# A graph layer with LayerNorm: A transposed by the host instead of on TensorE, and a first stage in eight PSUM banks

### What is the reference?

```python
def adjacent_mat(adj):
    adj = adj + jnp.eye(adj.shape[0], dtype=adj.dtype)
    deg = jnp.sum(adj, axis=1)
    dinv = jnp.where(deg > 0, deg ** (-0.5), 0.0).astype(adj.dtype)
    return dinv[:, None] * adj * dinv[None, :]

h = jnp.maximum(_layernorm(x, axis=-1), 0.0)     # (x - mean) / sqrt(var + 1e-5)
M = adjacent_mat((adj + adj.T) * 0.5)
out = x + adj @ (M @ h)
```

### What does the change do?

The host hands over A.T beside A, both padded below with repeated tail rows so that the packed tail (a further block Y of 96 rows) is loaded rather than copied on the chip. Both are loaded in whole blocks of rows, A into a window S of six blocks and A.T into AT. GpSimd adds 2I on the diagonal, one VectorE instruction adds the row of A.T and sums it, and the transposes, their copies and the copies of tail rows are gone. Stage one holds eight blocks of columns in all eight banks, stage two makes three, stage three eleven; the ring has three slots, each a row of head and rest. Mean, variance and Relu of x are three passes of ScalarE and one small multiply, in place of VectorE's statistics. The number of products is as before. The core of the diff:

```diff
-def graph_layer(nc: bass.Bass, x: bass.AP, A: bass.AP, out: bass.AP):
+def graph_layer(nc: bass.Bass, x: bass.AP, A: bass.AP, AT_in: bass.AP, out: bass.AP):
...
+    LO = 8
+    LOC = LO * P
+    HIC = N - LOC
+    SECOND = [*range(LO, NB - 2), NB - 1, NB - 2]
+    AROWS = 6
+    XBUFS = 3
+    SLOTS = 3
     EPS = 1e-5
     TINY = 1.1754943508222875e-38
+    FIRST_CUTS = ((0, 512), (512, LOC), (LOC, N))
...
-            def load_x(m):
-            for n in range(NB - 1):
+            def fetch_x(b):
+                r = rows_of(b)
+                if b >= XBUFS:
+                    sp.wait_ge(xr_ready, b - XBUFS + 1)
+                sp.dma_start(x_in[0:r, b % XBUFS, :], x[b * P:b * P + r, :]).then_inc(load_x[b], 16)
+            fetch_x(0)
+            for j, (c0, c1) in enumerate(FIRST_CUTS):
+                sp.dma_start(AT[:, 0, c0:c1], AT_in[0:P, c0:c1]).then_inc(load_first[j], 16)
+                sp.dma_start(S[:, 0, c0:c1], A[0:P, c0:c1]).then_inc(load_first[j], 16)
+            for b in range(1, NB + 1):
+                r = rows_of(b)
+                fetch_x(b)
+                sp.dma_start(AT[0:r, b, :], AT_in[b * P:b * P + r, :]).then_inc(load_row[b - 1], 16)
+                if b >= AROWS:
+                    sp.wait_ge(rests, b - AROWS + 1)
+                    sp.wait_ge(hi_copied, b - AROWS + 1)
+                sp.dma_start(S[0:r, b % AROWS, :], A[b * P:b * P + r, :]).then_inc(load_row[b - 1], 16)
...
-            def add_columns(n, groups):
+            def powers(b):
+                r = rows_of(b)
+                pool.wait_ge(squares_ready, b + 1)
+                nc.gpsimd.tensor_scalar(base[0:r, b, 0:1], squares[0:r, b:b + 1], 1.0 / D, EPS,
+                                        ALU.mult, ALU.add).then_inc(var_ready, 1)
+                pool.wait_ge(var_ready, b + 1)
+                pool.wait_ge(degree_ready, b + 1)
+                nc.gpsimd.tensor_tensor(power[0:r, b, :], base[0:r, b, :], neg_half[0:r, :],
                                         ALU.pow).then_inc(power_ready, 1)
...
-            def store_row(n, _, q, a, b):
-            def store_column(n, _, q, a, b):
-            def head_lo(n):
+            def x_moments(b):
+                r = rows_of(b)
+                if b >= XBUFS:
+                    act.wait_ge(g_ready, b - XBUFS + 1)
+                act.wait_ge(load_x[b], 16)
+                nc.scalar.activation(xr[0:r, b % XBUFS, :], x_in[0:r, b % XBUFS, :], ACT.Copy,
+                                     accum_out=x_sum[0:r, b:b + 1]).then_inc(x_summed, 1)
+                act.wait_ge(x_summed, b + 1)
+                nc.scalar.mul(minus_mean[0:r, b:b + 1], x_sum[0:r, b:b + 1], -1.0 / D).then_inc(mean_ready, 1)
+            def x_centre(b):
+                r = rows_of(b)
+                act.wait_ge(mean_ready, b + 1)
+                nc.scalar.activation(xr[0:r, b % XBUFS, :], x_in[0:r, b % XBUFS, :], ACT.Square,
+                                     bias=minus_mean[0:r, b:b + 1],
+                                     accum_out=squares[0:r, b:b + 1]).then_inc(squares_ready, 1)
+                act.wait_ge(squares_ready, b + 1)
+                nc.scalar.activation(xr[0:r, b % XBUFS, :], x_in[0:r, b % XBUFS, :], ACT.Relu,
+                                     bias=minus_mean[0:r, b:b + 1]).then_inc(xr_ready, 1)
+            def head_row(k):
+                wait_slot(act, k)
+                act.wait_ge(row_summed, k + 3)
+                nc.scalar.copy(ring[:, k % SLOTS, 0, 0:LOC], S[:, k % AROWS, 0:LOC]).then_inc(heads, 1)
+            def copy_hi(b):
+                r = rows_of(b)
+                act.wait_ge(row_summed, b + 3)
+                nc.scalar.copy(S_hi[0:r, b, :], S[0:r, b % AROWS, LOC:N]).then_inc(hi_copied, 1)
+            def scale_g(b):
+                r = rows_of(b)
+                act.wait_ge(scale_ready, b + 1)
+                act.wait_ge(xr_ready, b + 1)
+                nc.scalar.activation(g[0:r, min(b, FULL), b - min(b, FULL), :], xr[0:r, b % XBUFS, :], ACT.Copy,
+                                     scale=g_scale[0:r, b:b + 1]).then_inc(g_head, 1)
...
+            x_moments(0)
+            x_centre(0)
+            head_row(0)
+            scale_g(0)
+            copy_hi(0)
+            x_moments(1)
+            x_centre(1)
+            for n in range(1, FULL):
+                head_row(n)
+                copy_hi(n)
+                x_moments(n + 1)
+                scale_g(n)
+                x_centre(n + 1)
+            head_row(X)
+            copy_hi(X)
+            x_moments(Y)
+            x_centre(Y)
+            scale_g(X)
+            copy_hi(Y)
+            scale_g(Y)
+            act.wait_ge(hi_copied, NB + 1)
+            head_column(C_SECOND)
+            head_column(C_SECOND + 1)
+            act.wait_ge(rests, FULL + 1)
+            act.wait_ge(g_ready, NB + 1)
             for i in range(LO):
+                act.wait_ge(bank_done, i + 1)
                 z_evac(i, bank[i])
...
-            def statistics(n):
-            def mean_and_variance(n):
+            def add_rows(b):
+                r = rows_of(b)
+                dve.wait_ge(load_row[b - 1], 32)
+                dve.wait_ge(diag_added, b + 1)
+                nc.vector.scalar_tensor_tensor(out=S[0:r, b % AROWS, :], in0=S[0:r, b % AROWS, :], scalar=1.0,
+                                               in1=AT[0:r, b, :], op0=ALU.mult, op1=ALU.add,
+                                               accum_out=row_sum[0:r, b:b + 1]).then_inc(row_summed, 1)
+                dve.wait_ge(row_summed, b + 3)
...
+            def scales(b):
+                r = rows_of(b)
+                dve.wait_ge(power_ready, b + 1)
+                nc.vector.scalar_tensor_tensor(out=d_scale[0:r, b:b + 1], in0=row_sum[0:r, b:b + 1], scalar=0.0,
+                                               in1=power[0:r, b, 1:2], op0=ALU.is_gt, op1=ALU.mult
+                                               ).then_inc(d_ready, 1)
+                dve.wait_ge(d_ready, b + 1)
+                nc.vector.tensor_scalar(g_scale[0:r, b:b + 1], d_scale[0:r, b:b + 1], 0.5, power[0:r, b, 0:1],
+                                        ALU.mult, ALU.mult).then_inc(scale_ready, 1)
+            def rest_row(k):
+                dve.wait_ge(heads, k + 1)
+                nc.vector.tensor_tensor(ring[:, k % SLOTS, 1, 0:LOC], S[:, k % AROWS, 0:LOC],
+                                        ring[:, k % SLOTS, 0, 0:LOC].bitcast(f32), ALU.subtract).then_inc(rests, 1)
...
+            def tail_g(b):
+                r = rows_of(b)
+                part = b - X
+                dve.wait_ge(g_head, b + 1)
+                dve.wait_ge(scale_ready, b + 1)
+                nc.vector.tensor_scalar(xr[0:r, b % XBUFS, :], xr[0:r, b % XBUFS, :], g_scale[0:r, b:b + 1],
+                                        dup_rows[0:r, :], ALU.mult, ALU.mult).then_inc(g_scaled, 1)
+                dve.wait_ge(g_scaled, part + 1)
+                nc.vector.scalar_tensor_tensor(out=g[0:r, FULL, part, :], in0=g[0:r, FULL, part, :].bitcast(f32),
+                                               scalar=head_sign[0:r, :], in1=xr[0:r, b % XBUFS, :],
+                                               op0=ALU.mult, op1=ALU.add).then_inc(g_ready, 1)
...
+            degree(0)
+            rest_row(0)
+            scales(0)
             rest_g(0)
+            for n in range(1, FULL):
+                add_rows(n)
+                degree(n)
+                if n > 1:
+                    rest_g(n - 1)
+                rest_row(n)
+                scales(n)
+            add_rows(X)
+            degree(X)
+            rest_g(FULL - 1)
+            add_rows(Y)
+            degree(Y)
+            rest_tail_row()
+            scales(X)
+            scales(Y)
+            tail_g(X)
+            tail_g(Y)
+            dve.wait_ge(hi_copied, NB + 1)
+            rest_column(C_SECOND)
+            rest_column(C_SECOND + 1)
             for i in range(LO):
                 z_rest(i, bank[i], i + 1)
...
-            def transpose_for_row(n, _, q, a, b):
-            def transpose_for_column(n, _, q, a, b):
             def step(k):
+                pe.wait_ge(heads, k + 1)
+                pe.wait_ge(g_head, k + 1)
+                for parts in ((0, 0), (1, 0), (0, 1)):
+                    if parts == (1, 0):
+                        pe.wait_ge(rests, k + 1)
+                    if parts == (0, 1):
+                        pe.wait_ge(g_ready, k + 1)
+                    for i in range(LO):
+                        last = product(bank[i][:, :], k, i * P, P, g[:, k], P, parts, k == 0 and parts == (0, 0),
+                                       False)
+                last.then_inc(chunk_used, 1)
+            def tail_step():
+                pe.wait_ge(rests, X + 1)
+                pe.wait_ge(g_ready, NB + 1)
+                for i in range(LO):
+                    product(bank[i][:, :], X, i * P, P, g[:, FULL], P, (0, 0), False, False)
```

(233 more changed lines are left out.)

546 lines of the change are left out of this document (124 added, 422 removed).

### What does the profiler show before the change?

One profiled execution on the slowest core, in us unless ns is written; L12 is line 12 of the kernel. 1 busy time (PEld: TensorE's weight loads), 2 busy tenths in 40 slices (PEclk: granted clock), 3 DMA queues, 4 the chain that ended last, 5 costly groups with the idle time before them and its releaser, 6 DMA issues.

```text
span 195.8 us, 2568 instructions
## 1 busy us (share of the span) xinstructions
PE 182.5 (93%) x825; PEld 145.0 (74%) x825; DVE 100.6 (51%) x245; ACT 70.4 (36%) x152; POOL 34.4 (18%) x55
## 2 busy tenths in 40 slices
PE   1885999799999999999999999999999999999992
PEld 1683887568777788888767888888888888888761
DVE  0579889889999975672243220643243243242101
ACT  2772555656457552842323321311311311311000
POOL 1375666656333120000000000000000000000000
PEclk9999699999999999999999999999999999999998
DMA  6999937123310026100000187110110110111011
GB/s 183 332 343 271 331 100 218 49 55 92 112 54 33 0 71 153 45 0 0 0 3 0 31 302 264 55 54 0 54 54 0 54 54 0 54 54 48 5 54 31
DMA packets 13838, 17.67 MB, mean 90 GB/s; under 512 B 1145, under 2 KB 7747, under 8 KB 13829
## 3 DMA queue, kind: packets, MB, share of 16 engines
q1 hardware_dynamic: 13829, 17.56, 28.9%
HBM read 12.88 MB, written 2.77 MB: 80 GB/s over the span
## 4 chain that ended last, share of the span: by engine, by line
PE 66%; DVE 2%; POOL 0%; issue 0%; POOLq 0%
PE bank L750 66%; DVE ring L558 0%; DVE g L576 0%; POOL power L348 0%; DVE y_out L687 0%; DVE xr L513 0%; DVE g_scale L569 0%; DVE positive L545 0%; DVE degree L543 0%; DVE base L546 0%; PE bank L723 0%; DVE base L506 0%; POOLq L332 0%; POOLq L347 0%
## 5 line engine op out<-in xcount | busy, mean ns | idle before, releaser
L750 PE MATMUL bank<-g,ring 128*128 128x512 f32 (+1 forms) x352 | 87.9, 402 | 0.2 <-DVE g L576 0.2
L750 PE MATMUL bank<-z,ring 128*128 128x512 f32 (+1 forms) x352 | 80.8, 391 | 0.0
L750 PEld LDWEIGHTS bank<-z,ring 128*128 128x128 f32 (+1 forms) x352 | 64.7, 184 | 15.9
L750 PEld LDWEIGHTS bank<-g,ring 128*128 128x128 f32 (+1 forms) x352 | 63.2, 185 | 16.3 <-issue 2.0
L586 DVE TENSOR_TENSOR ring<-AT,ring 128x768 fp32r<-128x768 f32 (+3 forms) x22 | 17.5, 799 | 52.8 <-ACT ring L424 44.3
L424 ACT CAST ring<-AT 128x768 fp32r (+5 forms) x22 | 16.7, 759 | 61.4 <-PE bank L750 61.4
L340 POOL TENSOR_TENSOR A_lo<-A_lo,AT 128x128 f32<-128x128 f32 (+3 forms) x26 | 18.0, 715 | 10.7 <-PE bank L723 6.6
L723 PE MATMUL bank<-ident,A_lo 128*128 128x128 f32 (+1 forms) x51 | 11.5, 337 | 5.3 <-ACT AT L364 3.8
L416 ACT ACTIVATE g<-xr,g_scale 128x512 fp32r<-128x512 f32 (+1 forms) x12 | 8.6, 723 | 18.4 <-DVE g_scale L569 18.4
L723 PEld LDWEIGHTS bank<-ident,A_lo 128*128 128x128 f32 (+1 forms) x51 | 8.3, 181 | 9.0 <-ACT AT L364 5.5
L348 POOL TENSOR_TENSOR power<-base,neg_half 128x2 f32<-128x2 f32 (+1 forms) x11 | 10.7, 972 | 20.6 <-DVE base L546 19.0
(11 more groups left out here) (44 smaller groups left out, 83.8 us busy)
## 6 DMA issues: line engine op xcount, KB each, us to landing
x_in<-in_x_dram SPq DMA_DIRECT2D x10, 256.0 KB, 2.8
x_res<-in_x_dram SPq DMA_DIRECT2D x1, 2560.0 KB
out_dram<-y_out SPq DMA_DIRECT2D x10, 256.0 KB
A_hi<-in_adj_dram SPq DMA_DIRECT2D x7, 293.0 KB, 5.1
A_lo<-in_adj_dram SPq DMA_DIRECT2D x8, 256.0 KB, 6.0
A_lo<-in_adj_dram SPq DMA_DIRECT2D x2, 320.0 KB, 4.3
A_lo<-in_adj_dram SPq DMA_DIRECT2D x1, 384.0 KB, 3.3
A_lo<-in_adj_dram SPq DMA_DIRECT2D x2, 192.0 KB, 5.9
```

Source lines behind the costliest of these rows:

```text
L750: return nc.tensor.matmul(dst, stationary, rhs[0:r, parts[1], :], start=first, stop=final)
```

### How long did it take before?

| what | value |
| --- | --- |
| time, median of 3 (lowest, highest) | 196.93 us (196.55, 197.51) |
| span of the profiled execution | 195.8 us |
| TensorE busy, products and transposes | 182.5 us, 93% of the span, 825 matmuls |
| VectorE, ScalarE, GpSimd busy | 100.6, 70.4, 34.4 us |
| products on g (L750), busy | 87.9 us, 352 |
| products on z (L750), busy | 80.8 us, 352 |
| transposes (L723 and L739), busy | 20.0 us, 91 |
| DMA moved | 17.67 MB |

### What did the forecast say?

ScalarE was to pace stage one, barely, at about 5.7 us a row; first product 11.5, tenth step ends 69.4, tail 77.6, products 181.3, last sum and store 3.6: span 184.9, plus 1.1 and 1 for clock: 187 us, range 183 to 195.

### Did it help?

The edit saved 7.9% of the run time.

The changed kernel takes 181.41 us (180.69 to 181.94) against 197.06 us, a ratio of 0.9206 (95% interval 0.9179 to 0.9233): 15.6 us less, more than was forecast. The span went from 195.8 to 180.2 us. In one and the same run the time is about 1.7 us above the span (181.94 and 180.2 us in the profiled one); 1.1 us is the distance from the span of the profiled execution to the median of the times, and it is 1.2 us here.

The account below looks back on a forecast made before the run.

Parts of the forecast that it names:

- the first 64 us: Stretch before the unbroken run of 559 products from 64.03 us; the only place the change was expected to win time.
- the number of products and their pace: On TensorE: at least 704 products in either kernel, 0.229 us each, 161.4 us, left alone by the change.
- the 91 transposes: TensorE work before 64 us, 20.0 us of busy time, expected to go together with the copies out of PSUM.
- the feed of the changed kernel: Loads 4.9 us, VectorE 4.6, ScalarE 5.6 per block of rows; ScalarE sets the pace at about 5.7, against 5.5 a step.
- four passes over x: ScalarE's work on x for each block of rows, forecast at 0.725 us a pass.
- the small ones and hand-offs: ScalarE's short instructions and hand-offs between engines for each block of rows, forecast at about 1.2 us.
- the second step: Second 24-product step of TensorE, forecast to start 6.8 us after the first product at 11.5 us.
- along the rows: Steps up to the tenth, paced by ScalarE at about 5.7 us; the tenth forecast to start at 63.9 us.
- the tail: After the tenth step: two blocks of x through ScalarE and VectorE, a 4.5 us gap, then 16 products ending at 77.6.
- the first z: A forecast gap of 1 us on TensorE after the tail's products, ahead of the last 96 and 352 products.
- 1 us for the clock: Added to the sum because gaps in TensorE's work may cost clock, as at 0.83 from 20 to 30 us.
- 0.7 us of start: Concerns the first product, forecast at 11.5 us: first row landed at about 7.5, then add, head, power, scale and g.

### Why the time fell further than forecast

The direction and the place were right: nothing but the first 64 us could give time, and the number of products and their pace behind it stayed. Two steps failed, a reading of where the gain lay and a term of the sum.

The first took the 91 transposes, 20.0 us of TensorE's busy time, for what the change could win. The count itself was short, as the kernel before has 121; two groups on the same lines were left out (us busy, mean ns, idle before):

```profile
L739 PE MATMUL bank<-ident,A_lo 128*128 128x128 f32 x15 | 3.9, 362 | 4.3 <-DMA A_lo<-in_adj_dram 4.3
L723 PE MATMUL bank<-ident,A_hi 128*128 128x128 f32 (+2 forms) x15 | 2.7, 257 | 0.0
```

Nor do such lengths add up, since matmuls overlap: TensorE as a whole was busy for 182.5 us before and 164.4 after. Above all, the time of the transposes was no limit in the kernel before, though TensorE read 9.0 to 10.0 us busy in every 10 us from 20 to 70. With each group of transposes replaced by one cheap product TensorE was busy 6.1 us less, and the kernel took 196.48 us beside 196.91. Stage one was paced by the feed of rows, the way of a row through loads, adds, head, scale and g over four engines. With the transposes and the copies out of PSUM taken out of the kernel before, the g of the ninth row still started 48.7 us after that of the first, beside 48.9 with them (that kernel took 208.01 us, but through a late load of its own, for which TensorE waited 10.0 us further on). With VectorE lightened as well, and the late load out of the way, it was 44.7 us, and the kernel took 191.6; VectorE lightened alone gave 195.6, and together with cheap transposes 194.5. The transposes had for the most part filled waits that were there anyway.

So the main cause is that TensorE no longer waits for rows, as they come faster and each brings it more work. In the changed kernel the g of the ninth row starts 40.6 us after that of the first; from the third row to the ninth they are 4.74 us apart, and each brings 24 products, 5.60 us, in place of 18, so that from 12.2 to 176.6 us all 704 products run without a gap, in 164.4 us. Before, first to last product took 178.2 us (13.98 to 192.23): 3.9 us of it TensorE was idle, and most of the other 9.9 us beyond 164.4 went into transposes between the products (an estimate: 81 of them at about 0.1 us, by six that together took 0.57 us, are 8 us). With the transposes gone and the feed left as it was, TensorE waited there instead. That is 13.8 of the 15.6 us of span, and the first product 1.8 us earlier is the rest. It needs both sides: with 91 float32 products of 128 by 128 put back on TensorE the changed kernel took 201.25 us, with the moments back on VectorE 190.71, with 1 us more of ScalarE a row 190.53.

The second step that failed is a term of the sum, the feed of the changed kernel. ScalarE was taken for 5.6 to 5.7 us a row and measured 4.74: four passes over x came to 2.4 us and not 2.9, the head to 0.94, not 1.13, and the small ones and hand-offs to 1.0, not 1.2; in part this is because instructions overlap by about 0.1 us. With 5.7 the feed was slower than a step, and the forecast had waits of 8.4 us (1.3 at the second step, 1.6 along the rows, 4.5 at the tail, 1.0 at the first z), and 1 us for the clock. Measured waits: none, as the feed gains almost 0.9 us a row on TensorE and has the tail ready in time, and the clock read 1.00. Against that stand 3.0 us of products (164.4, not 161.4) and 0.7 us of start (12.2, not 11.5). The products are slower in stage one: the first step took 7.5 us, the nine behind it 5.60 each and not 5.5. That first step also hid what wait there was at the second, whose g was done at 18.5 us and which began at 19.7. In sum 187.0 - 8.4 - 1.0 + 3.0 + 0.7 = 181.3, beside 181.41 measured.

With ScalarE lengthened to 5.82 us a row the changed kernel took 190.53 us, 9.1 more, where the forecast had 9.4 for waits and clock together. So a slow feed does cost about what was forecast, but that the sums agree so well is in part luck: some 1.9 us were lost along the rows and 3.8 at the tail, nothing at the second step or the first z, and the clock fell to 0.50 for 4 us behind the tail, which cost more than the 1 us put down for it (9 products ran in these 4 us, where 18 or 19 run at 1.00).

What stays open is how the 10.2 us between 191.6 and 181.4 divide between eight banks and rows that come in whole. The traces show where they lie: 7.6 us are waits for g, 4.3 of them ahead of the second row, and 2.3 us a longer busy time of the same products (166.7 beside 164.4). An estimate: at a feed of 4.74 us, six banks with 18 products of 4.13 us would lose 0.6 us a row, 6 us over ten rows. Eight banks alone were not tried.

### What carries over to other kernels?

An engine that reads 90% busy in a stage need not be what holds it: take its extra work away and see whether the time moves before counting that work as gain. A list of the costliest groups is not a count: add up all groups of a line. Where rows are fed to TensorE, compare the period of the feed with the length of a step; work per row (more PSUM banks) can hide a feed, and once it is hidden every microsecond on TensorE counts again. For a chain of instructions on one engine, take start to start from a timeline, not the sum of mean lengths. And work given to the host, here the transposition of A, does not show in the device time.

### What was not expected of the hardware?

One VectorE instruction stretched fourfold beside GpSimd. In the kernel before with transposes and copies out of PSUM taken out and VectorE lightened, from the timeline:

```profile
11.61 3.97 POOL L355 TENSOR_TENSOR A_lo<-A_lo,AT 128x128 f32<-128x128 f32 x7
11.91 3.40 DVE L582 SCALAR_TENSOR_TENSOR g<-xr,g_scale,g 128x512 fp32r<-128x512 f32 x1 [0.79 <-ACT g L439]
```

The rest of g took 3.40 us here, and 2.93 in the first row of the kernel before, where 0.74 is usual; in the changed kernel, whose GpSimd adds to no more than one block of a row, its longest was 0.76. The Trainium skill (SBUF — State Buffer, section "SBUF: two separate sides") says that VectorE with two SBUF inputs and a GpSimd instruction that reads SBUF lock each other out for a whole instruction; the trace agrees that VectorE's is held up, and here over a run of GpSimd's adds (seven in 3.97 us) rather than a single one. That GpSimd is the cause was not tried by itself.

Whole rows loaded at 404 to 413 GB/s from 10 to 30 us, and the left operand of stage three, AT, loaded late and at once in the kernel without transposes, at 421, where the pieces of blocks before came to 338 from 10 to 15 us. The Trainium skill (DMA: Bandwidth & Descriptors, section "Specifications") puts the limit of HBM for one core at about 358 GB/s and that of the fabric at 435; with this one core at work the measurement is above the first and below the second, and it decides.

The first products are slow though the granted clock reads 1.00: in the changed kernel 9 take 3.81 us between 12 and 16 us, where 19 take 4.00 between 20 and 24. With the moments put back on VectorE TensorE waited 5.2 us, and the clock itself then read 0.50 from 76 to 80 us, half speed, 1.2 GHz, and 0.75 in the mean from 80 to 85.
